# Gated attention of a four-layer kernel: three-term bf16 products replaced by fp32 products in four row groups

**Profile.** One profiled execution on the slowest core, in us unless ns is written; L12 is line 12 of the kernel. 1 busy time (PEld: TensorE's weight loads), 2 busy tenths in 40 slices (PEclk: granted clock), 3 DMA queues, 4 the chain that ended last, 5 costly groups with the idle time before them and its releaser, 6 DMA issues. The chain is left out here.

```text
span 2359.5 us, 29623 instructions; the slowest of 8 cores (2340.8 to 2359.5 us)
## 1 busy us (share of the span) xinstructions
PE 1894.6 (80%) x11174; PEld 1033.2 (44%) x11174; DVE 1815.8 (77%) x1411; ACT 1155.5 (49%) x1872; POOL 1288.9 (55%) x631
## 2 busy tenths in 40 slices
PE   7896358878878888788788756685799999989998
PEld 3332134444444444444444412342343333368886
DVE  2899249999999999999999935694776666354666
ACT  3575255857566575748475402001124454645554
POOL 0143149999999999999999900052320000024663
PEclk9898669999999999999999978788899999999999
DMA  2367992716446251718162085945000000000000
GB/s 59 97 240 236 266 176 78 202 55 134 135 97 157 70 202 44 212 52 217 46 157 103 10 247 149 187 81 65 0 1 1 1 1 1 1 1 4 7 8 10
DMA packets 114651, 224.65 MB, mean 95 GB/s; under 512 B 43872, under 2 KB 50576, under 8 KB 114128
## 3 DMA queue, kind: packets, MB, share of 16 engines
q1 hardware_dynamic: 114512, 222.78, 36.3%
HBM read 151.73 MB, written 71.01 MB: 94 GB/s over the span
## 5 line engine op out<-in xcount | busy, mean ns | idle before, releaser
L714 POOL TENSOR_TENSOR b_hid<-b_hid,b_c_row 128x1024 f32<-128x1024 f32 x240 | 565.8, 2364 | 52.0 <-ACT b_carry L767 30.4
L860 PE MATMUL b_p_op<-b_diag_b,b_dtx_t 128*128 128x128 f32 x3072 | 397.7, 283 | 165.5 <-DVE b_hid L821 157.3
L860 PEld LDWEIGHTS b_p_op<-b_diag_b,b_dtx_t 128*128 128x128 f32 x3072 | 363.0, 194 | 329.6 <-DVE b_hid L821 184.5
L704 POOL TENSOR_TENSOR b_inp<-ahead_room,b_b_row 128x1024 f32<-128x1024 f32 x192 | 454.0, 2364 | 9.3 <-DMA b_b_row<-row_scratch 9.3
L899 PE MATMUL b_p_y<-b_hid,kept_ident 64*64 64x512 f32 x3072 | 373.1, 596 | 7.7 <-POOL b_hid L714 6.8
L821 DVE TENSOR_TENSOR_SCAN b_hid<-b_decay,b_carry,b_p_op 128x1024 f32<-128x1024 f32 x144 | 336.1, 2334 | 2.7 <-PE b_p_op L860 1.5
L821 DVE TENSOR_TENSOR_SCAN b_hid<-b_p_op,b_carry,b_inp 128x1024 f32<-128x1024 f32 x144 | 336.6, 2337 | 0.0
L767 ACT ACTIVATE b_carry<-b_hid 128x1 f32<-128x1 f32 x384 | 76.3, 199 | 338.1 <-DVE b_hid L821 334.4
L1615 DVE TENSOR_REDUCE g_part_max<-g_p_s 128x1 f32<-128x1024 f32 x128 | 155.4, 1221 | 98.0 <-PE g_p_s L1722 97.1
L763 ACT ACTIVATE b_decay<-ahead_room,ahead_a_neg 128x1024 f32<-128x1024 f32 x192 | 217.7, 1134 | 0.0
L763 ACT ACTIVATE b_p_op<-ahead_room,ahead_a_neg 128x1024 f32<-128x1024 f32 x192 | 211.6, 1102 | 0.1
(11 more groups left out here) (226 smaller groups left out, 2887.4 us busy)
## 6 DMA issues: line engine op xcount, KB each, us to landing
b_c_row<-row_scratch SPq DMA_DIRECT2D x80, 512.0 KB, 16.9
b_b_row<-row_scratch SPq DMA_DIRECT2D x64, 512.0 KB, 17.0
xs_scratch<-a_xs SPq DMA_DIRECT2D x16, 768.0 KB, 6.3
dt_scratch<-a_dt SPq DMA_DIRECT2D x16, 768.0 KB, 7.2
dtx_scratch<-a_dtx SPq DMA_DIRECT2D x16, 768.0 KB, 5.8
ahead_room<-dt_scratch SPq DMA_DIRECT2D x24, 512.0 KB, 3.7
ahead_room<-dtx_scratch SPq DMA_DIRECT2D x24, 512.0 KB, 3.6
ahead_room<-xs_scratch SPq DMA_DIRECT2D x24, 512.0 KB, 5.4
```

Source lines behind the costliest of these rows:

```text
L704: pool.tensor_tensor(inp[:, turn % NI, :], dtx[:, g % 2, :], b_row[:, i, :], ALU.mult).then_inc(s["input_pool"], 1)
L714: pool.tensor_tensor(h, h, c_row[:, i, :], ALU.mult).then_inc(s["product_pool"], 1)
L860: mm = pe.matmul(p_op[:, u % NS, block_of(b)], dtx_t[:, g % 2, block_of(b)], diag_b[:, k, block_of(b)], start=True, stop=True)
```

**Timings so far.**

| quantity | before |
| --- | --- |
| time, median of 3 (lowest to highest) | 2363.7 us (2360.87 to 2389.71) |
| the profiled execution: time / span of its slowest core | 2361.32 us / 2359.5 us |
| span of the 8 cores | 2340.8 to 2359.5 us |
| mean granted TensorE clock of core 0 | 0.942 |
| busy over the span: TensorE / VectorE / ScalarE / GpSimd | 1894.6 / 1815.8 / 1155.5 / 1288.9 us |
| maxima of the gated attention (VectorE), 128 of 128x1024 | 155.4 us busy, 1221 ns each |
| its exponentials (ScalarE), 128 of 128x1024 | 129.3 us busy, 1023 ns each |

**Task.**

```python
def _L2_conv_ref(x, Wq, Wk, Wv, Wout):
    q = jnp.einsum('oc,bchw->bohw', Wq, x)
    k = jnp.einsum('oc,bchw->bohw', Wk, x)
    v = jnp.einsum('oc,bchw->bohw', Wv, x)
    B, Ci, H, W = k.shape
    kf = k.reshape(B, Ci, H * W)
    vf = v.reshape(B, Ci, H * W)
    beta = jnp.einsum('bchw,bcL->bLhw', q, kf)
    beta = jax.nn.softmax(beta, axis=1)
    out = jnp.einsum('bLhw,bcL->bchw', beta, vf)
    att = jax.nn.sigmoid(jnp.einsum('oc,bchw->bohw', Wout, out))
    return att * x + x
```

**Change tried.** Queries and keys are kept in fp32, four times over, in row groups of 32 rows (24 used). The weights of the values stand in the free columns of the key weights (7 of them in each of the four groups, after a row that the bias sets to one), so that transposes of the key tensor give the values. The maxima and scores of one step are one fp32 matmul on 24 or 25 rows in each of the four row groups. The maximum goes out and back as one fp32 row, to four rows of the query tensor. Scores go to three single banks, the maxima, transposes and outputs to two two-bank slots; the exponential is issued for each bank. The weighing runs in every step, for two key blocks by two halves of the queries. The gate is a tanh on ScalarE, and its last multiplication and addition with x move from VectorE to GpSimd.

```diff
-    NSLOT = 3
-    QUADS = NT * UNITS // 2
+    SLOTS, BANKS = 2, 3
...
-        k_hhh = sb("k_hhh", [128, L], BF16)
-        second = sb("second", [128, 2, L], BF16)
-        q_hmh = sb("q_hmh", [R3, L], BF16)
+        k4, q4 = sb("k4", [128, L]), sb("q4", [128, L])
...
+            for t in range(NT):
+                cols = slice(t * TT, (t + 1) * TT)
+                pool.wait_ge(s["gate"], t + 1)
+                pool.sem_inc(s["pool_go"], 1)
+                pool.tensor_scalar(normed[:, t % 2, :, :], normed[:, t % 2, :, :], 0.5, 1.5, ALU.mult, ALU.add
+                                   ).then_inc(s["factor"], 1)
+                pool.wait_ge(s["factor"], t + 1)
+                pool.tensor_tensor(x[:, :, cols], normed[:, t % 2, :, :], x[:, :, cols], ALU.mult).then_inc(s["out"], 1)
...
             def weights_of(n):
-                filled(act, ("s", n))
-                wait(act, s["weighed"], ((n - NP) // 2 + 1 if n >= NP else 0))
-                act.activation(prob[:, n % NP, :], slot(("s", n)), ACT.Exp).then_inc(s["emptied_by_act"], 1)
+                freed(act, s["weighed"], n, NP)
+                for j in range(2):
+                    bank_filled(act, ("s", n, j))
+                    act.activation(prob[:, n % NP, j * TT:(j + 1) * TT], bank(("s", n, j)), ACT.Exp
+                                   ).then_inc(s["bank_taken"], 1)
...
-                act.activation(normed[:, t % 2, :, :], normed[:, t % 2, :, :], ACT.Sigmoid).then_inc(s["gate"], 1)
+                act.activation(normed[:, t % 2, :, :], normed[:, t % 2, :, :], ACT.Tanh, scale=0.5).then_inc(s["gate"], 1)
...
+            def turn_values(i):
+                key = ("v", i)
+                claim_slot(key)
+                pe.wait_ge(s["bank_taken"], taken_at[("k", ((i + 1) * VB * 128 - 1) // TT, 0)])
+                pe.sem_inc(s["pe_go"], 1)
+                for b in range(VB):
+                    kb = i * VB + b
+                    mm = pe.transpose(slot(key)[:, b * 128:(b + 1) * 128], k4[:, kb * 128:(kb + 1) * 128], ident[:, :])
+                mm.then_inc(s["slot_filled"], 1)
...
             def scores_for_max(k):
...
                 for j in range(2):
+                    g = 2 * (k % 2) + j
                     c = slice(h * PAIR + j * TT, h * PAIR + (j + 1) * TT)
-                    to = slot(key)[:, j * TT:(j + 1) * TT]
-                    pe.matmul(to, second[0:R3, 0, rows], k_hhh[0:R3, c], start=True, stop=False)
-                    mm = pe.matmul(to, q_hmh[:, rows], second[0:R3, 1, c], start=False, stop=True)
-                mm.then_inc(s["filled"], 1)
+                    mm = pe.matmul(slot(key)[:, j * TT:(j + 1) * TT], q4[rows(g), i * 128:(i + 1) * 128], k4[rows(g), c],
+                                   start=True, stop=True, tile_position=(DP * g, 0))
+                mm.then_inc(s["slot_filled"], 1)
...
+            def scores(n):
+                t, u = n // UNITS, n % UNITS
+                if u == 0:
+
+                    pe.wait_ge(s[f"max_row{t % 2}"], (t // 2 + 1) * 16 * G)
+                    pe.sem_inc(s["pe_go"], 1)
+                for j in range(2):
+                    key = ("s", n, j)
+                    claim_bank(key)
+                    g = 2 * ((n + AHEAD + 1) % 2) + j
+                    kb = 2 * u + j
+                    pe.matmul(bank(key), k4[rows(g, D + 1), kb * 128:(kb + 1) * 128],
+                              q4[rows(g, D + 1), t * TT:(t + 1) * TT], start=True, stop=True,
+                              tile_position=(DP * g, 0)).then_inc(s["bank_filled"], 1)
+
+            def weigh(n):
+
+                t, u = n // UNITS, n % UNITS
+                pe.wait_ge(s["bank_taken"], taken_at[("s", n, 1)])
...
                 for j in range(2):
                     for h in range(2):
-                        mm = pe.matmul(slot(key)[0:kept.h_dim, j * TT:(j + 1) * TT], kept.h_wk[:, h, :],
-                                       x[:, h, c], start=(h == 0), stop=(h == 1))
-                mm.then_inc(s["filled"], 1)
...
+                        g = j + 2 * h
+                        q = j * TT + h * HALF_Q
+                        mm = pe.matmul(p_o[DP * g:DP * (g + 1), 0:HALF_Q], va[:, 2 * u + j, :],
+                                       prob[:, n % NP, q:q + HALF_Q], start=(u == 0), stop=(u == UNITS - 1),
+                                       tile_position=(0, DP * g))
                 mm.then_inc(s["weighed"], 1)
```

More of the change, by code:

```diff
@@ L1405, in gated_attention @@
     MAXES = KB * PARTS
+    NP = 6
+    LAG = 2
     AHEAD = MAX_T + 6
-    EARLY_LAG = 2
-    VPARTS = NT
+    SLOTS, BANKS = 2, 3
+    VB = PAIR // 128
+    KEY_PIECES = KEYS_AHEAD * PAIR // TT
     plan = []
     early = 0
-    for t in range(NT + 1):
-        plan += [("qk", t), ("v", t)] * (t < NT) + [("split", t)]
-        while early < min(MAX_T, (t - EARLY_LAG) * QB // 2):
+    for t in range(NT + 2):
+        if t < NT:
+            plan += [("q", t), ("k", t)]
+        if t % 2 == 0 and t:
+            plan.append(("v", t // 2 - 1))
+        while early < min(MAX_T, (t - 1) // 2 * QB):
             plan.append(("max", early))
             early += 1
-    plan += [("max", k) for k in range(early, MAX_T)] + [("top", 0)]
+    plan += [("max", k) for k in range(early, MAX_T)] + [("top", 0), ("turn", 0)]
     for n in range(MAX_T - AHEAD, SPAN + 12):
-        if 0 <= n < SPAN:
-            plan.append(("s", n))
         k = n + AHEAD
@@ L1426, in gated_attention @@
             plan.append(("max", k))
+        if 0 <= n < SPAN:
+            plan.append(("s", n))
         if k < MAXES and k % MAX_T == MAX_T - 1:
             plan.append(("top", k // MAX_T))
-        if k - 1 < MAXES and k % MAX_T == 0 and k:
+        if k - 1 < MAXES and k % MAX_T == 0 and k // MAX_T > 1:
             plan.append(("turn", k // MAX_T - 1))
-        for what, lag in (("weigh", LAG), ("o", LAG + 1), ("gate", 10), ("finish", 11)):
+        for what, lag in (("weigh", LAG), ("o", LAG + 1), ("gate", 9)):
             m = n - lag
-            if 0 <= m < SPAN and (m % 2 if what == "weigh" else m % UNITS == UNITS - 1):
+            if 0 <= m < SPAN and (what == "weigh" or m % UNITS == UNITS - 1):
                 plan.append((what, m if what == "weigh" else m // UNITS))
-    for i in range(KEYS_AHEAD):
-        plan.insert(plan.index(("gate" if i == 0 else "finish", NT - 1)), ("key", i))
+    plan += [("key", i) for i in range(KEY_PIECES)]
+    end = plan.index(("gate", NT - 1))
+    plan = plan[:end] + plan[-KEY_PIECES:] + plan[end:-KEY_PIECES]
     def max_block(k):
         return (k % QB, k // QB) if k < MAX_T else (k // PARTS, k % PARTS)
[L1445 to L1453, removed]
+    by_slot = [e for e in plan if e[0] in ("v", "max", "turn", "o")]
+    slot_at = {e: i for i, e in enumerate(by_slot)}
+    by_bank = []
+    for what, n in plan:
+        if what in ("q", "k", "key"):
+            by_bank.append((what, n, 0))
+        elif what == "s":
+            by_bank += [(what, n, 0), (what, n, 1)]
+        elif what == "o":
+            by_bank.append(("den", n, 0))
+    bank_at = {e: i for i, e in enumerate(by_bank)}
+    taken_at = {e: i + 1 for i, e in enumerate(e for e in by_bank if e[0] != "den")}
     def before(what, key):
         return sum(w == what for w, _ in plan[:plan.index(key)])
-    def wait(engine, semaphore, value):
-        if value > 0:
-            engine.wait_ge(semaphore, value)
     with ExitStack() as ctx:
@@ L1501, in _, with bank_filled @@
+        def bank_filled(eng, key):
+            eng.wait_ge(s["bank_filled"], bank_at[key] + 1)
         @block.sync
         def _(sp):
-            def maxima(t):
+            for t in range(NT):
                 hold(sp, s["sp_go"], s["max_t"], t + 1)
-                sp.dma_start(rowmax_d[:, t * TT:(t + 1) * TT].rearrange("r (k p) -> k r p", p=128),
-                             max_t[:, t % 2, :, :]).then_inc(s["max_st"], 16)
+                cols = rowmax_d[:, t * TT:(t + 1) * TT]
+                sp.dma_start(cols.rearrange("r (k p) -> (r k) p", p=128), max_t[:, t % 2, :]).then_inc(s["max_st"], 16)
@@ L1508, in maxima @@
                 hold(sp, s["sp_go"], s["max_st"], (t + 1) * 16)
[L1509 to L1515, removed]
+                for g in range(G):
+                    r = DP * g + D
+                    sp.dma_start(q4[r:r + 1, t * TT:(t + 1) * TT], cols).then_inc(s[f"max_row{t % 2}"], 16)
@@ L1517, in _ @@
         @block.gpsimd
         def _(pool):
[L1519 to L1534, removed]
@@ L1535, in _ @@
-            for t in range(NT):
[L1538 to L1542, removed]
+            pool.memset(unit_row[:, :], 0.0).then_inc(s["unit_row"], 1)
+            for g in range(G):
+                pool.wait_ge(s["unit_row"], g + 1)
+                pool.affine_select(out=unit_row[:, :], in_=unit_row[:, :], compare_op=ALU.not_equal, fill=1.0,
+                                   base=-(DP * g + D), pattern=[[0, 1]], channel_multiplier=1).then_inc(s["unit_row"], 1)
```

(192 more changed lines are left out.)

144 lines of the change are left out of this document (42 added, 102 removed).

**After the run.** New time over old: 1.0354, so slower.

The changed kernel took 2472.15 us (median of four executions, 2436.33 to 2514.13) against 2362.42 us. In some executions, of either kernel, the cores of one die run at a lower granted clock than the others and take longer; ratios here are taken over the executions without that, which for the changed kernel are those of 2436.33 and 2466.39 us. It stands at 1.0354 of the kernel before, 95% interval 1.028 to 1.0429: slower. The profiled execution is the one of 2436.33 us, with a span of 2434.3 us on core 0.

The account below looks back on a forecast made before the run. TensorE was taken to bound the gated attention's loop, busy 76.31 of 80 us at full clock. Loop 60 us less, stretch ahead 18 less, finish 3 more: -75 us, so 2288 us, range 2255 to 2330 us.

Parts of the forecast that it names:

- the loop's sum: Gated attention's main loop: 128 steps of 1.65 us plus eight tile ends of 4.5 us, 247 us, 60 us less.
- The four row groups: Each loop step: the four fp32 matmuls overlap, so maxima and scores take 0.9 to 1.1 us.
- strongest counter-case: Loop: four full-width fp32 streams do not overlap, 3.4 us of matmuls a step, about 2555 us; slower by over 2%: 0.04.
- the rivals: Loop: no overlap of the fp32 streams, about 2555 us, or overlap in pairs only, about 2330 us; no separate chances.
- The step: One of the 128 steps of the gated attention's main loop, estimated at 1.65 us.
- The stretch ahead of the loop: Gated attention before its loop: without splits, with transposes for value projections, about 50 us instead of 68.6, 18 less.
- The tail: Last tile's finish: moves to GpSimd, whose passes are about 2 us longer; plus 3 us.

**Why the prediction was wrong.**

The prediction was 2288 us, 75 us less; the kernel became 110 us slower by the medians, and its ratio to the kernel before is 1.0354.

**The main cause is TensorE's clock in the loop.** The step that failed is the loop's sum, 128 steps of 1.65 us and eight tile ends of 4.5 us = 247 us: it took the full clock that this stage had before for granted. In the changed kernel the mean granted clock of the loop was 0.65, against 1.00 before, and the loop took 366.3 us instead of 307.3 us. That is 59 of the 75 us between the profiled spans. With the stops at six tile ends filled by thirty needless matmuls, the kernel went from 1.0354 to 1.0041 of the time before, and the loop of its slowest core to 300.2 us.

**The cause has two parts.** The first is a stop of TensorE of 2.10 us at a tile end. It waits there because both two-bank slots of PSUM wait for VectorE, which needs 3.36 us for the reciprocal and 1.23 us for the product; the kernel before, with three slots, stood for 0.62 us there and for 1.22 us at another place of each tile, and its clock held. In the changed kernel the clock fell to 0.50 at each of the six stops on the slowest core, and at 44 of 48 over the eight cores. Lengthening the stop to 2.23 us in the old kernel, by one more reciprocal of 128x256, made its clock fall too, again at 44 of 48. Shortening the reciprocal in the changed kernel to a quarter of its columns, the others left out, kept the clock at 1.00 over five tile ends. The Trainium skill, "TensorE: Matmul & The Clock Gate", section "HAM oscillation — how this bites in real kernels", describes a kernel whose DMA wait of about 3 to 5 us, once per tile of its loop, puts it back to the low clock in every tile. The trace shows the same pattern with a shorter stop: 2.10 us were enough here.

The second part is how long the clock stays low. In the old kernel with the longer stop it was back after 3.4 us, 6.8 us at one of the six, in the changed kernel after 27 to 34 us and at the last stop after 48, though TensorE was busy 26.91 of 27 us in the first such stretch. With five matmuls on all 128 rows behind each stop rather than in it, the clock still fell but was back after 3.4 us, at some first stops 6.8 us, and the kernel took 1.0096 of the time before. So most of the loss is the slow return under row-group work. Which trait of that work keeps the clock low, its 24 rows, its fp32 or its small weighing blocks, was not parted. The loop also starts at half clock, for 20 us on the slowest core, in a slow stretch that begins ahead of it.

**The four row groups overlapped nearly as forecast.** The prediction put the four matmuls of a step at 0.9 to 1.1 us; at full clock they take 1.15 and 1.32 us by turns. Its strongest counter-case, streams that do not overlap and 2555 us, did not happen: the kernel became slower for a reason that was not among the rivals.

**The step was a little too cheap.** It said 1.65 us; six steps at full clock from 1843.28 to 1854.11 us take 1.80 us each, and a step at half clock 3.03 us. By 128 x 1.80 us and eight tile ends of 4.2 us (two blocks of 1.06 us and the stop) a loop at full clock would take about 264 us, an estimate, where the prediction said 247 and the old kernel needs 307.

**The stretch ahead of the loop was forecast 18 us shorter and became 4.3 us longer** (73.9 against 69.6 us; the prediction put the old one at 68.6, a slip in the subtraction). The splits are gone, but TensorE waits three times 1.41 us for VectorE's maxima between the projections, with two slots for them, and from 1741 us on the mean clock is 0.56.

**The tail was forecast 3 us longer and is 4.8 us longer.** The last pass moved to GpSimd, and the last gate now stands behind all six key tiles on ScalarE instead of behind the first: it starts 8.6 us after its input is ready, where it started 2.9 us after it.

**Nothing was booked for the weights.** The copies for four row groups and the values in the key's columns raise the small loads from 18 to 40. The load of the Mamba scan's next input stands behind them in the same queue and is issued 8.2 us later; TensorE waits 9.1 us for it, and the scan's sums last 11.4 us longer. Over the eight cores of the two profiles they took 1034.7 to 1037.6 us after and 1023.5 to 1026.3 us before.

These last terms explain why the clock alone is not the whole account. With the clock held at 0.98 through nearly all of the loop, by nine blocks of needless matmuls, the loop took 282 us and the kernel 2372.14 us, equal to the kernel before. With the short reciprocal one execution took 2347.01 us. The 25 to 37 us won in the loop (17 us on the slowest core of the run with nine blocks, where the clock fell once more) are met by 16 to 20 us lost around it.

**What to carry to other kernels.**

A faster inner step can turn a fixed wait beside it into a longer stop of TensorE. Before booking a gain at full clock, look for the stops that the new step no longer hides: here a reciprocal of 3.36 us and one slot fewer turned 0.62 us into 2.10 us (how much of it is the faster step and how much the missing slot was not run), and on the slowest core 27 us or more at half clock followed each such stop. When a layout needs more copies of its weights, count the loads and look at which stage's queue carries them.

**What the runs showed of the hardware.**

TensorE can be busy almost without a gap and stay at half clock. In the changed kernel it was busy 26.91 of 27 us at 0.50 before the clock rose; under bf16 work on 96 rows it rose after 3.4 or 6.8 us, and with a block of five fp32 matmuls on 128 rows after 3.5 us. Once at full clock, the same row-group work held it for 190 us.

A stop of about 2 us does not always bring the clock down: four of 48 did not, in the changed kernel (2.10 us) as in the old one with the longer stop (2.23 us).

In the last part of the loop, where no maxima run and a step uses only two of the four row groups, the clock fell within 3.1 us of a stop of 0.85 us, on five of the eight cores; on the other three the stop was 0.75 to 0.82 us and the clock stayed. That the stop alone did it is not shown. The timeline of TensorE on core 0, after:

```profile
2095.92 1.24 PE L1684 MATMUL g_p_s<-g_q,g_k 25*128 25x512 f32 x4 [0.85 <-DVE g_recip L1599]
2097.09 0.64 PE L1701 MATMUL g_p_o<-g_prob,g_va 128*32 128x256 f32 x8
2097.66 1.28 PE L1684 MATMUL g_p_s<-g_q,g_k 25*128 25x512 f32 x4
2098.87 0.98 PE L1701 MATMUL g_p_o<-g_prob,g_va 128*32 128x256 f32 x8
```

The weighing takes 0.64 us at full clock and 0.98 us one step later, as the clock falls; the windows from 2100 to 2130 us stand at 0.50. Stops of 0.84 us in front of the filling matmuls, in the part with all four row groups, left the clock at 1.00.
